# Cross attention and low-rank FFN: the exchange's DMA issues split between two queues, the filler work reordered, and ACT's exponentials ahead of its copies

### What is the reference?

```python
x = x + xattn(layernorm(x), ctx, ctx)     # 16 heads of 32, causal
x = x + ffn(layernorm(x))
# xattn: q = xn @ Wq.T + bq ; k, v = ctx @ Wk.T + bk, ctx @ Wv.T + bv
#        softmax(causal(q k^T / sqrt(32))) v, then @ Wo.T + bo
# ffn:   (gelu(x U1 V1 + b1) U2) V2 + b2   # 512 -> 128 -> 2048 -> 128 -> 512
```

### Which lines change?

The exchange's 16 pieces are issued 7 by SyncE and 9 by GpSimd for u = 0, and 8 and 8 for u = 1 (12 and 4, and 11 and 5, before). GpSimd issues the residual's accumulating DMA at the end of group 3, behind its second exchange. In groups 1 and 2 turns and products alternate strictly; ("v", 2) moves to group 2 and ("q", 0) to group 3. In the third slot ScalarE makes the exponentials of all four heads before it empties what the first half has filled. VectorE takes the statistics of the next batch's tokens before the block transposes.

```diff
-        BY_POOL = (4, 5)
+        BY_POOL = (9, 8)
...
-                return [("o", 0), ("c", 0), ("o", 1), ("c", 1), ("o", 2), ("c", 2), ("c", 3), ("o", 3)]
+                return [("c", 0), ("o", 0), ("c", 1), ("o", 1), ("c", 2), ("o", 2), ("c", 3), ("o", 3)]
...
             if g == 2:
-                return [("v", 0), ("x", 0), ("x", 1), ("v", 1), ("x", 2), ("x", 3), ("k", 0), ("q", 0)]
-            return [("q", 1), ("k", 1), ("v", 2), ("v", 3)]
+                return [("v", 0), ("x", 0), ("v", 1), ("x", 1), ("v", 2), ("x", 2), ("k", 0), ("x", 3)]
+            return [("q", 0), ("v", 3), ("q", 1), ("k", 1)]
...
                     exchange(grp, 0)
-                    if g == 3:
-                        pool.wait_ge(xres_set, b * 16 + 16)
-                        pool.dma_start(xres[:, :, :], x[bass.ds(b, 1), :, :].rearrange("a (t p) d -> p (a t) d", p=P),
-                                       accum_op=ALU.add).then_inc(residual_ready, 16)
                     if begun and g != 1:
                         attn_lo(grp - 1, (g - 1) % NG)
                     exchange(grp, 1)
                     if begun and g == 1:
                         attn_lo(grp - 1, 0)
+                    if g == 3:
+                        pool.wait_ge(xres_set, b * 16 + 16)
+                        pool.dma_start(xres[:, :, :], x[bass.ds(b, 1), :, :].rearrange("a (t p) d -> p (a t) d", p=P),
+                                       accum_op=ALU.add).then_inc(residual_ready, 16)
...
                     exps(b, kind, slot, (0, 1))
-                    empty(g, u, 0)
+                    if u < 2:
+                        empty(g, u, 0)
                     exps(b, kind, slot, (2, 3))
+                    if u == 2:
+                        empty(g, u, 0)
                     empty(g, u, 1)
...
                     if u == 0 and begun:
                         reciprocals(grp)
+                    if g == 0 and kind != "last" and u:
+                        if u == 1:
+                            dve.wait_ge(x_loaded, b * 16 + 32)
+                        tile_stats(2 * u - 2)
+                        tile_stats(2 * u - 1)
                     if u < 2:
                         turn_blocks(b, g, u)
                     empty(g, u, 1)
...
-                    if g == 0 and kind != "last" and u:
-                        if u == 1:
-                            dve.wait_ge(x_loaded, b * 16 + 32)
-                        tile_stats(2 * u - 2)
-                        tile_stats(2 * u - 1)
```

### Where does the old version spend its time?

One profiled execution on the slowest core, in us unless ns is written; L12 is line 12 of the kernel. 1 busy time (PEld: TensorE's weight loads), 2 busy tenths in 40 slices (PEclk: granted clock), 3 DMA queues, 4 the chain that ended last, 5 costly groups with the idle time before them and its releaser, 6 DMA issues. The chain is left out here.

```text
span 1029.2 us, 20498 instructions
## 1 busy us (share of the span) xinstructions
PE 922.8 (90%) x7205; PEld 702.6 (68%) x7205; DVE 692.2 (67%) x1880; ACT 642.7 (62%) x1683; POOL 249.3 (24%) x424
## 2 busy tenths in 40 slices
PE   5998899889989898998989898896579999999998
PEld 5776676667667676666766676675467777877776
DVE  5667668667657876765876677576735766676654
ACT  4567566656655765665666566565416667767665
POOL 1122323333233232323324232333301011100000
PEclk9999999999999999999999999999889999999999
DMA  8243764565466556456546645575826347654446
GB/s 286 56 117 73 156 166 114 132 170 142 123 152 159 139 129 164 131 138 167 143 127 148 167 126 123 120 195 149 180 72 164 109 117 144 164 132 114 103 94 131
DMA packets 90922, 142.43 MB, mean 138 GB/s; under 512 B 22466, under 2 KB 34242, under 8 KB 90692
## 3 DMA queue, kind: packets, MB, share of 16 engines
q1 hardware_dynamic: 73156, 108.08, 39.1%
q0 software_dynamic: 17664, 33.05, 16.0%
HBM read 65.55 MB, written 16.78 MB: 80 GB/s over the span
## 5 line engine op out<-in xcount | busy, mean ns | idle before, releaser
L729 DVE CUSTOM_DVE_ANT_0 score_ps<-score_ps,causal_add 128x128 f32<-128x128 f32 (+3 forms) x512 | 232.8, 522 | 90.2 <-PE score_ps L981 90.2
L591 ACT ACTIVATE probs_wide<-score_ps,shift 128x512 f32<-128x512 f32 (+1 forms) x256 | 160.0, 644 | 81.2 <-DVE shift L729 81.2
L523 POOL DMA_DIRECT2D turned<-halfway x288 | 143.8, 516 | 113.6 <-DVE halfway L720 99.7
L720 DVE STREAM_TRANSPOSE halfway<-probs_wide 128x512 f32<-128x512 f32 (+1 forms) x256 | 140.4, 604 | 0.3 <-ACT probs_wide L591 0.3
L591 ACT ACTIVATE probs_last<-score_ps,shift 128x256 f32<-128x256 f32 (+1 forms) x256 | 104.3, 428 | 51.7 <-DVE shift L729 51.7
L1282 DVE TENSOR_TENSOR hT<-gelu,hT 128x512 fp32r<-128x512 f32 x128 | 88.0, 690 | 70.0 <-ACT hT L1269 69.7
L1262 ACT ACTIVATE gelu<-psf,b1c 128x512 f32<-128x512 f32 x128 | 88.1, 688 | 49.0 <-PE psf L1403 45.3
L981 PE MATMUL score_ps<-k,q 32*128 32x512 f32 (+3 forms) x1024 | 97.5, 473 | 23.0 <-ACT probs_wide L591 14.8
L892 PE MATMUL ring<-xnT,wqT 128*128 128x512 f32 x384 | 105.6, 412 | 6.2 <-DVE xnT L705 6.2
L1412 PE MATMUL psf<-hT,wkT 128*128 128x512 f32 x384 | 108.7, 399 | 2.3 <-DVE hT L1282 1.8
L1403 PE MATMUL psf<-pT,wqT 128*128 128x512 f32 x384 | 109.5, 401 | 0.0
(11 more groups left out here) (127 smaller groups left out, 1481.4 us busy)
## 6 DMA issues: line engine op xcount, KB each, us to landing
turned<-halfway SPq DMA_DIRECT2D x384, 64.0 KB, 2.4
turned<-halfway SPq DMA_DIRECT2D x352, 48.0 KB, 2.0
xbuf<-in_x_dram SPq DMA_DIRECT2D x8, 1024.0 KB, 5.5
vc<-in_ctx_dram SPq DMA_DIRECT2D x8, 1024.0 KB, 6.7
turned<-halfway POOLq DMA_DIRECT2D x128, 64.0 KB, 2.3
xres<-x_scratch SPq DMA_DIRECT2D x8, 1024.0 KB, 8.3
xres<-in_x_dram POOLq DMA_DIRECT2D x8, 1024.0 KB, 9.9
x_scratch<-xres SPq DMA_DIRECT2D x32, 256.0 KB, 2.6
```

What stands on the lines that cost most here:

```text
L523: pool.dma_start(arrived(u, i, j), turned_block(u, i, j)).then_inc(exchanged_pool[u], 16)
L591: done = nc.scalar.activation(probs[u][:, h, c0:c1], score_ps[:, h, c0:c1], ACT.Exp, scale=-1.0, bias=shift[:, par, h, i:i + 1], accum_out ...
L720: nc.vector.transpose(halfway[u][:, :, h, :, :].rearrange("p j k c -> p k j c"), probs[u][:, h, 0:(NT - u) * P].rearrange("p (k j c) -> p ...
L729: done = nc.vector.tensor_tensor_reduce(out=score_ps[:, h, c0:c1], in0=score_ps[:, h, c0:c1], in1=causal_add[:, S - (c1 - c0):S], scale=1. ...
```

### How fast was the old version?

| | before |
|---|---|
| median of 3 runs | 1033.38 us (1033.35 to 1037.36) |
| the profiled execution | 1031.01 us, span 1029.2 us |
| PE busy | 922.8 us (90%) |
| DVE busy | 692.2 us (67%) |
| ACT busy | 642.7 us (62%) |
| POOL busy | 249.3 us (24%) |
| mean granted clock of TensorE | 0.978 |

### What happened to the run time?

The kernel now needs 4.9% less time.

| | before | after |
|---|---|---|
| median | 1033.41 us (1033.35 to 1037.36) | 983.12 us (981.25 to 987.5) |
| ratio | | 0.9511, 95% interval 0.9472 to 0.9549 |
| span of the profiled execution | 1029.2 us | 979.4 us |
| PE busy | 922.8 us (90%) | 910.7 us (93%) |
| POOL busy | 249.3 us (24%) | 374.5 us (38%) |

The change saves 50.3 us, 4.9%.

The account below looks back on a forecast made before the run. TensorE was taken to bound the attention phase, idle at a few places once in a batch. Exchange 22 plus order 14 gave 36 us, less 4 for moved waits: 32 us, about 1001 us, range 984 to 1023.

Parts of the forecast that it names:

- the exchange's term: First weighing of a batch: its lateness goes with the exchange's edits, 4.2 us x 7 = 29 us, of which 22 counted.
- the fear: Second exchange: the moved residual now meets the other half's landing, so 22 of 29 us are counted.
- the long queue of SyncE: Exchange by DMA: SyncE issues 12 of 16 pieces in 7.90 us, GpSimd's 4 take 1.96; the late first weighing costs 4.2 us.
- The alternation: Turns and products alternating: removes ring waits of 1.07, 1.38 and 0.89 us, 6.4 + 14.5 us; net 14 us.
- the late turn of the last tokens: x 3 ends its group, its copy and subtraction ahead of the next minima: about 1 us x 7 lost.
- the wait behind `xres`: One of TensorE's ring waits that alternation should remove, 6.4 us in the stretch from 100 to 690 us.
- The statistics' place: VectorE's statistics of the next batch's tokens, taken before the block transposes: worth nothing.
- The exponentials ahead of the copies: Third slot: saves the copy's share of 3.9 us, but holds copies back about 1.5 us: net 0.
- strongest way to the other side: All 32 third slots: held-back copies make TensorE wait 1.8 us each, 58 us against 36 gained: 1055 us; slower 0.07.
- waits that only move: Deduction from the summed gain of 36 us for waits that shift instead of going: 4 us.

### Why was the prediction wrong: the right place, but half of what the exchange cost?

**The main cause.** The gain comes from the exchange of the transposed probabilities by DMA. With its two edits alone, the even split of the issues and the residual's DMA behind the second exchange, the kernel took 987.57 us against 1034.8 us of the kernel before beside it: 47.2 us. The whole change took 983.12 us. The traces place 43.5 of the 47.2 us: 28.6 us in the first slots of batches 1 to 7, 10.5 us behind the last scores, 3.3 us in group 2 of the last batch, and 1.1 us in small pieces. The rest is that the traced execution of the kernel before (1031.01 us) was 3.8 us below the 1034.8 us.

**The step that failed: the size of the exchange's term.** It was forecast at 22 us and measured 47.2. The forecast read the 2.69 us wait of a batch's first weighing, and the slow matmuls behind it, as 4.2 us in each of seven batches, 29 us. It then counted 22, expecting the residual to hurt the other half instead. The slot did go from 10.6 to 6.6 us, 28.6 us over seven batches, all of it. The second exchange, for whose sake 7 us had been taken off, was not hurt: with both edits the second slot took 5.96 us in each of the seven batches. With the residual moved alone and SyncE left with 11 pieces, the second slot did rise, from about 6.1 to as much as 9.6 us, and the kernel took 1011.68 us. So the fear was right for that edit alone, and wrong for both together.

**What the forecast left out: the tail.** After the last batch no filler is left, and the same exchange held TensorE for 11.72 us in one wait of the kernel before. This wait lies behind 690 us, and the forecast took its waits from the stretch of 100 to 690 us alone. The time between the last scores and the FFN fell from 37.1 to 24.4 us with the change, and to 26.6 us with the exchange's two edits alone. That is 10.5 us which the sum did not have. The page before did show it: two of the 40 slices with a granted clock of 8 tenths, and PE at 5 tenths in the first of them, around 720 to 770 us.

**The mechanism named, the long queue of SyncE, was half of it.** The forecast took it as the reason that SyncE issued 12 of the 16 pieces, in a row. In the middle batches it was the 1 MB residual, in flight for 9.7 us from 291.7 us: in it three issues of SyncE took 1.44 to 1.62 us instead of 0.59, and their pieces landed after 5.5 to 7.0 us instead of 2.4. The last piece landed at 303.8 us, and TensorE's first weighing started at 303.85 us. Moving the residual alone, at the old split, brought the first slot to 6.59 us in every batch. The even split alone did so too, as its pieces were out ahead of the residual. In the tail it was the queue: SyncE issued 2 MB of loads only after its backlog, and the last exchange right behind them, and one issue took 7.77 us. With the residual moved alone the wait stayed, at 13.06 us (the residual still flew beside that exchange, so what the collision adds there is not separated), and the even split alone cut it to 1.56 us, with 7.68 us left at the second exchange, which still flew with the residual; only both edits left 1.55 and 2.34 us. The two edits alone are worth 40.2 us (split) and 23.1 us (residual), and 47.2 us together.

**The alternation was sized right, but by luck.** Turns and products in strict alternation were forecast to save 21 us of TensorE's waits for the ring's banks, less 7 for the late turn of the last tokens: 14 us. With the exchange's edits and the alternation (and the statistics' new place) the kernel took 973.86 us, 13.7 less than without the latter two. But the gain was all in group 2, 2.7 us in each of seven batches (23.3 to 20.6 us in a middle batch), or 19 us. The 7 us for the late turn never came: group 3 took 19.08 us before and after. Instead group 1 lost about 1 us in each of six batches. There the wait behind `xres`, forecast to go, stayed at 1.18 us in each batch: it only moved from the third slot to the second. No run leaves group 1's old order in place; by these slots it would be worth about 6 us, an estimate. The statistics' place was forecast at nothing; no run takes it alone, but group 0's second and third slots, where it acts, take 5.96 and 7.27 us with it as without it.

**The exponentials ahead of the copies were forecast at net zero and cost 9.3 us.** In the third slot ScalarE made the exponentials of all four heads before it emptied the ring's banks. With the copies put back between heads 1 and 2 the kernel took 973.86 us instead of 983.12 (the kernel before took 1034.8 us beside the one and 1033.41 beside the other). In the third slot of group 1 the bank that holds context tile 2 is claimed again by output tile 3, and its copy stood behind all eight exponentials. This is that stretch in the timeline of the kernel after:

```profile
325.49 0.65 PE L920 MATMUL ring<-ident,vc 128*128 128x128 f32 x4
...
329.40 0.40 ACT L591 ACTIVATE probs_last<-score_ps,shift 128x128 f32<-128x128 f32 x1
329.74 1.13 ACT L574 ACTIVATE cxT<-ring 128x512 fp32r<-128x512 f32 x2
...
330.41 0.69 DVE L708 TENSOR_TENSOR cxT<-ring,cxT 128x512 fp32r<-128x512 f32 x1 [2.05 <-ACT cxT L574]
...
331.16 4.32 PE L895 MATMUL ring<-woT,attnT 128*128 128x512 f32 x12 [1.82 <-DVE cxT L708]
```

The turn is done at 326.1 us, the copy starts at 329.74, behind the last exponential, and TensorE waits 1.82 us. In three of the six batches that wait cost more than itself: the granted clock was 0.76 in the 7 us from 329 us, between its two levels of 1.2 and 2.4 GHz, and the 12 matmuls took 4.32 us instead of 3.02. In the other three, behind the same wait, it stayed at 1.00. Over six batches the third slot of group 1 took 14.1 us more than with the copies in their old place. The third slot of group 0 gave back 3.2 us, and the stretch between the last scores and the FFN was 1.8 us shorter (24.4 against 26.2 us), mostly because the first 18 output matmuls took 4.38 us there instead of 5.97. The forecast's strongest way to the other side had this mechanism, but in all 32 third slots (58 us); it binds in six of them.

**The sum as measured:** 47.2 us for the exchange, 13.7 for the order, -9.3 for the exponentials, 51.6 us in all. These are successive differences of medians, so that they add up proves nothing. The kernel before was 1.4 us slower beside the experiments, which is why the first comparison had 50.3 us. Of the forecast's terms (22, 14, 0, less 4 for waits that only move), the first was too small by half, the second came out by luck, and the third was too small by 9.3 us.

### What carries over to other kernels?

A wait for a DMA is sized by what else is in flight and in the issuer's queue at that time: look at the landing time and the issue time piece by piece around the wait, before deciding whether to share the issues or to move the large transfer. Here either one alone cleared a batch's first slot. Two edits that clear the same wait are not to be added, and a cause found in the steady state is to be looked for in the tail as well, where nothing covers it. Before an engine's copies are put behind its long work, ask which of them frees a bank that is claimed next: one of four groups decided here. Before terms are added up, take the waits from the whole span and not from the steady stretch alone.

### What did the runs show of the hardware?

- Beside a 1 MB transfer issued by GpSimd some of SyncE's DMAs took longer to issue (1.44 to 1.62 us instead of 0.59, three in a row; 18 of 84 over the kernel before took more than 1.2 us), and not only to land (6.4 us instead of 2.4). Behind 2 MB of loads and an 8 KB one on its own queue a single issue took 7.77 us.
- Issues add up: SyncE's 23 of a group took 13.5 to 14.9 us of issuing in the groups without a residual, and 16.8 to 18.1 us in those beside one (batches 0 to 6), in a group of 19 to 24 us. The Trainium skill, "DMA: Bandwidth & Descriptors", section "Issuing engines are not separate DMA queues", says that initiating DMAs on several engines saves only the sequencer's time, which is usually small relative to the DMA. The trace agrees for one piece, which took 0.59 us to issue and landed after 2.4 us, but 12 and then 11 stood in a row on SyncE. Sharing them alone saved 40.2 us, a part of it because the first exchange then got ahead of the residual.
- A wait of TensorE of 2.69 us at the first weighing was followed by a granted clock of 0.66 in the 5 us from 303 us; it had been 1.00 in the 5 us from 296 us. The 32 matmuls behind the wait took 1.94 us instead of 1.08, so this slot lost 4.2 us to a wait of 2.7.
- A wait of 1.82 us in the third slot of group 1, in the kernel after, was followed by a granted clock of 0.76 over 7 us in three batches and by 1.00 in the other three.
- GpSimd issued 17 pieces in each group, about 0.5 us each (544 of them, 268.1 us in all, against 288 and 143.8 us before), and no wait of TensorE is put down to it.
